# Third attention: three unused products ahead of turning the weights, and a new order of steps

## What was changed

`turn_scaled` first waits until ScalarE has copied out what its bank held two steps before, then makes three unused products into that bank (from the third step of a stream on), and only then waits for the evened-out scores. The turning products overwrite the bank. All four tables of `TURNS` are replaced; that of TensorE is shown, those of the other three engines are replaced in the same manner and are left out.

```diff
--- before.py
+++ after.py
@@ -2971,9 +2971,10 @@
 
         def turn_scaled(j):
             out = turned_of(j)
-            pe.wait_ge(even_ready, j + 1)
             if j >= 2:
                 pe.wait_ge(z_ready, j - 1)
+                spare(pe, w, ps[SCALED + j % 2], 3)
+            pe.wait_ge(even_ready, j + 1)
             wide_rows = flat(e, j)
             for slot, at in enumerate((0, SEQ + REST, FIRST)):
                 pe.transpose(out[:, slot, 0:FIRST], wide_rows[0:FIRST, at:at + 128], w.ident[0:FIRST, 0:FIRST])
@@ -3349,27 +3350,30 @@
 
 TURNS = {
     "tensor": (
-        12, 1, 52, 1, 44, 4, 4, 1, 1, 57, 1, 44, 2, 6, 1, 1, 4, 1, 15, 18, 14, 1, 5, 1, 12, 12, 1, 5, 1, 12,
-        13, 1, 1, 1, 44, 1, 1, 14, 1, 2, 1, 1, 1, 2, 1, 3, 1, 3, 1, 8, 1, 3, 1, 4, 1, 17, 2, 2, 1, 7, 6, 2, 1,
-        1, 1, 1, 1, 1, 1, 1, 8, 1, 6, 3, 2, 4, 1, 23, 7, 1, 1, 1, 11, 6, 1, 1, 1, 1, 1, 8, 1, 2, 1, 3, 6, 1, 3,
-        1, 3, 1, 15, 1, 6, 1, 30, 1, 5, 26, 1, 36, 1, 5, 5, 1, 1, 1, 61, 5, 1, 1, 1, 61, 27, 29,),
+        4, 1, 2, 1, 102, 4, 4, 1, 1, 56, 1, 45, 2, 1, 1, 6, 4, 1, 14, 1, 1, 16, 1, 1, 15, 1, 3, 1, 12, 9, 1, 3,
+        1, 16, 1, 1, 6, 1, 5, 1, 37, 1, 3, 1, 5, 1, 2, 12, 1, 2, 1, 2, 1, 3, 1, 1, 1, 3, 1, 7, 1, 2, 1, 7, 1,
+        15, 2, 1, 1, 9, 6, 2, 1, 1, 1, 1, 1, 1, 1, 1, 7, 1, 2, 1, 5, 1, 1, 1, 1, 1, 1, 26, 5, 1, 6, 1, 5, 1, 3,
+        4, 1, 2, 1, 2, 1, 9, 1, 2, 1, 1, 6, 1, 3, 1, 3, 1, 17, 1, 4, 1, 12, 1, 20, 1, 2, 2, 1, 12, 1, 5, 1, 44,
+        1, 2, 1, 1, 4, 1, 1, 1, 47, 1, 13, 5, 2, 48, 1, 1, 2, 11, 1, 1, 8, 1, 6, 1, 8, 3, 1, 24,),
...
```

More of the change, by code:

```diff
@@ L3351 @@
     "tensor": (
[4 rows of a table removed]
-    "scalar": (
[4 rows of a table removed]
-    "vector": (
[8 rows of a table removed]
[5 rows of a table added]
+    "scalar": (
[5 rows of a table added]
+    "vector": (
[9 rows of a table added]
     "gpsimd": (
-        3, 2, 34, 34, 5, 4, 1, 1, 2, 3, 5, 1, 1, 2, 18, 9, 1, 3, 1, 3, 1, 1, 7, 1, 5, 2, 1, 4, 1, 7, 3, 3, 3,
-        3, 3, 3, 3, 3, 1, 1,),
+        2, 1, 1, 1, 34, 34, 5, 4, 1, 1, 2, 2, 1, 2, 5, 2, 17, 3, 1, 2, 1, 3, 1, 8, 10, 1, 3, 2, 2, 10, 3, 4, 2,
+        3, 3, 1, 2, 3, 2, 1, 1, 2,),
 }
```

## The program it belongs to

```python
def _L3_attn_ref(x, Wq, bq, Wk, bk, Wv, bv, Wo, bo):
    ...
    def qrt_damping(x):
        return jnp.sin(C1 * x) * jnp.exp(-(x * x) / PHI) + jnp.cos(C2 * x)
    ...
    scores = jnp.einsum('bhqd,bhkd->bhqk', q, k) / jnp.float32(math.sqrt(D_K))
    scores = ttt_filter(scores)
    attn = jax.nn.softmax(scores, axis=-1)
    attn = attn * qrt_damping(attn)
    ctx = jnp.einsum('bhqk,bhkd->bhqd', attn, v)
    ctx = ctx.transpose(0, 2, 1, 3).reshape(B, S, D_LATTICE)
    return ctx @ Wo + bo
```

## Where the time went without the edit

| | |
|---|---|
| time, median of 3 runs (range) | 1051.54 us (1049.32 to 1058.79) |
| time of the profiled execution | 1049.35 us |
| its span in the profile | 1047.6 us |
| TensorE busy | 857.2 us, 82% |
| VectorE busy | 761.8 us, 73% |
| ScalarE busy | 446.8 us, 43% |
| chain that ended last | PE 49%, DVE 25%, ACT 6%, issue 4% |
| one steady step of the third attention (from one `keep`, L3214, to the next in the chain of waits, 812.99 to 816.65 us) | 3.66 to 3.67 us |

### Profiler output for the unedited kernel

How to read it: one execution, slowest core, us unless ns; L and a number is a source line. 1 busy time by engine, 2 the same in 40 slices (tenths; PEclk the granted TensorE clock), 3 DMA queues, 4 the chain that set the end, 5 groups by cost and what they waited for, 6 DMA issues and landing times.

```text
span 1047.6 us, 17726 instructions
## 1 busy us (share of the span) xinstructions
PE 857.2 (82%) x6440; PEld 493.9 (47%) x6440; DVE 761.8 (73%) x1826; ACT 446.8 (43%) x993; POOL 156.5 (15%) x182
## 2 busy tenths in 40 slices
PE   3677678799888889889776898899988688886996
PEld 1233234433556657457335376433355335552575
DVE  7886687786576782595487665776589895998575
ACT  1662763311322206316442512332278863898332
POOL 1362262210000202001242520000000000000000
PEclk8798698998989999899888999999995566657598
DMA  7100000000000000000000000000000000000000
GB/s 223 48 1 1 0 1 0 2 0 1 1 1 1 2 2 3 1 2 3 2 0 2 0 2 3 1 1 0 1 2 1 0 1 1 1 1 1 1 8 8
DMA packets 3000, 8.54 MB, mean 8 GB/s; under 512 B 1593, under 2 KB 1593, under 8 KB 2721
## 3 DMA queue, kind: packets, MB, share of 16 engines
q1 hardware_dynamic: 2914, 7.41, 2.4%
HBM read 7.08 MB, written 0.34 MB: 7 GB/s over the span
## 4 chain that ended last, share of the span: by engine, by line
PE 49%; DVE 25%; ACT 6%; issue 4%; POOL 1%; DVEq 0%; ACTq 0%; POOLq 0%
PE banks L1687 3%; PE banks L2759 3%; PE banks L2778 3%; PE banks L619 3%; DVE ffn_maxima L1911 2%; PE banks L1301 2%; PE banks L1971 2%; PE banks L1186 2%; PE banks L1845 1%; PE banks L2950 1%; DVE attn_low L3214 1%; PE banks L1529 1%; DVE attn_e L3232 1%; DVE attn_e L3241 1%; DVE xn L1120 1%
## 5 line engine op out<-in xcount | busy, mean ns | idle before, releaser
L599 POOL TENSOR_TENSOR sums<-sums,neg_half 82x4 f32<-82x4 f32 x44 | 44.8, 1029 | 543.4 <-DVE sums L556 543.4
L732 POOL TENSOR_TENSOR mamba_drive<-mamba_spread_b,mamba_dtx 128x328 f32<-128x328 f32 x64 | 56.6, 890 | 58.3 <-ACT mamba_spread_b L890 28.9
L1015 DVE TENSOR_TENSOR_SCAN mamba_state<-banks,mamba_drive 128x328 f32<-128x328 f32 x64 | 53.5, 836 | 12.1 <-ACT banks L898 5.9
L797 PE MATMUL banks<-mamba_prod,p_embed 128*128 128x328 f32 x128 | 50.5, 481 | 3.9 <-DVE mamba_y L1006 3.3
L1998 ACT ACTIVATE ffn_probs<-banks 82x984 f32<-82x984 f32 x32 | 30.6, 983 | 45.3 <-PE banks L1860 45.0
L619 PE MATMUL banks<-p_embed 128*32 128x256 f32 x168 | 46.4, 400 | 0.8 <-ACT mamba_hid L921 0.5
L1687 PE MATMUL banks<-low,xT 128*82 128x512 f32 x64 | 36.5, 711 | 10.4 <-issue 10.4
L2817 ACT ACTIVATE ffn2b_act<-banks 128x328 f32<-128x328 f32 (+1 forms) x44 | 19.4, 444 | 53.5 <-PE banks L2759 53.5
L1911 DVE TENSOR_REDUCE ffn_maxima<-banks 82x4 f32<-82x328 f32 x64 | 38.6, 660 | 3.8 <-PE banks L1872 3.3
L3329 ACT ACT_TABLE_LOAD x23 | 29.5, 1283 | 27.4 <-DVE ffn_z L1232 12.4
L890 ACT ACTIVATE mamba_spread_b<-banks 128x328 f32<-128x328 f32 x64 | 28.3, 442 | 30.0 <-PE banks L768 30.0
(11 more groups left out here) (438 smaller groups left out, 2311.9 us busy)
## 6 DMA issues: line engine op xcount, KB each, us to landing
p_rest<-p_rest_dram SPq DMA_DIRECT2D x1, 2476.0 KB
low<-p_low_rest_dram SPq DMA_DIRECT2D x1, 1524.5 KB
patches<-p_patches_dram SPq DMA_DIRECT2D x3, 288.0 KB, 3.8
p_pairs<-p_pairs_dram SPq DMA_DIRECT2D x1, 514.0 KB
p_scan<-p_scan_dram SPq DMA_DIRECT2D x1, 419.5 KB
p_narrow_rest<-p_narrow_rest_dram SPq DMA_DIRECT2D x1, 381.0 KB
h<-p_text_dram SPq DMA_DIRECT2D x2, 164.0 KB
out_dram<-h SPq DMA_DIRECT2D x4, 82.0 KB
```

The lines of the kernel that those rows point to most:

```text
L599: pool.tensor_tensor(sums, sums, half, ALU.pow).then_inc(rstd_ready, 1)
L732: pool.tensor_tensor(drive[:, q % 3, :], spread_b[:, q % 3, :], dtx[:, g, :], ALU.mult).then_inc(drive_ready, 1)
L797: pe.matmul(S[:, 0:COLS], w.ident[:, :], prod[:, q % 3, :], start=(q % QG == 0), stop=(q % QG == QG - 1)).then_inc(y_sum, 1)
L1015: dve.tensor_tensor_scan(state[:, q % 3, :], decay_bank(q), drive[:, q % 3, :], 0.0, ALU.mult, ALU.add).then_inc(scanned, 1)
```

## A guess before measuring

VectorE was taken to set the pace where the change acts. Savings on TensorE's chain of waits, 6.5 us a stream, 13 in all, were about halved: 1051.5 - 7 gives 1044.5 us, between 1032 and 1058.

## On the chip

The edit cost 2.0% of the run time.

| | before | after |
|---|---|---|
| median of the executions (range) | 1054.92 us (1049.32 to 1058.79), 4 runs | 1076.46 us (1070.57 to 1078.24), 4 runs |
| span in the profile | 1047.6 us | 1075.1 us |
| mean granted clock of TensorE | 0.862 | 0.874 |

The ratio is 1.0199, with a 95% interval of 1.013 to 1.0267. The time of one and the same kernel varies from execution to execution more than this difference: later on the kernel before took 1047.97 to 1081.76 us in 25 executions and 1044.04 to 1077.43 us in 18. Of all its 47 executions 9 took 1070 us or more; of the changed kernel all 4 did.

The account below looks back on a forecast made before the run.

Parts of the forecast that it names:

- The new order I cost at nothing: All four engines' moved steps: given no cost, since the profile does not price them; said to widen the range both ways.
- The clock rises to 0.8 to 0.9, and the step does not grow: Steps of the third attention: TensorE's clock from 0.50 to about 0.8 to 0.9, step staying 3.67 us, VectorE full.
- The term for the three products of a step: Added products in the third attention's steps: 0.379 us each at the high clock, 1.14 us a step.
- 8 us of weighing and value products behind the steps would become 4: From 842.10 to 850 us: TensorE's low-clock work on the chain of waits falls from 8 us to 4.
- about 5 us while the steps start would become 2.5: Start of the third attention's steps: TensorE's low-clock work on the chain of waits falls from about 5 us to 2.5.
- The named way to a slower kernel: Third attention's steps: clock stays 1.2 GHz, step 5.25 us, 28 steps add 44 us, 1095 us in all; little weight.
- A worse order: No place or size given: moved steps slow the kernel; shares the 0.18 chance of slower by over 1%.

## Afterwards

### Why the prediction was wrong

The forecast was 1044.5 us, between 1032 and 1058; the kernel took 1076.46 us, 2% more than before.

**The main cause is the new order of steps in the early layers.** With the new order and without the products the kernel took 1080.27 us (ratio 1.0221); with the products and the old order the ratio was 0.9972 (0.9915 to 1.0028). With the new order up to the end of the first attention alone it was 1.0157 (1.0055 to 1.0259), and with the new order only from the third attention on, products included, 0.9925 (0.9886 to 0.9965). By the traces the net 27.5 us are lost ahead of the first product of L2759, which is in the last layer ahead of the third attention: 12.3 us in the first attention, 6.5 us by the first product of the second layer (L1186), 5.1 us between the last key and value product of the second attention (L1687) and that first L2759, and 3.6 us in small pieces. In the first attention the traces show the mechanism: TensorE waits 2.48 us for VectorE (2.08 us before), the clock falls from 1.00 to 0.50 for some 30 us, and the stretch from the first to the last product of L1529 (there the values are weighed) takes 79.4 instead of 67.1 us. With unused products in that wait it took 68.7 us and the kernel 1067.56 us.

How far the other pieces belong to the order is seen by comparing all eight traces. The piece behind L1687 follows it: 81.7 to 81.9 us in the three traces with the new order there, 76.6 to 78.0 in the five with the old one. What is lost by the first L1529, where the first attention starts to weigh, follows it too: 5.3 to 8.3 us in the four traces with the new order, 1.0 and 1.2 us in two with the old one, and 3.8 us in the one that started 3.7 us later. The 5.0 us inside the layer of L2759, which the end wins back, do not: from its first to its last product it takes 80.9 to 87.7 us with the old order and 85.9 to 88.0 with the new one. Nor does the fall of the clock towards the end of the first layer follow the order alone. The kernel after has it:

```profile
195.00:200.00 5.00, 4.38 (x40) 3.88 (x40) 2.11 (x5) 1.18 (x4) 1.38 (x2) 0.50 0.00 0
200.00:205.00 5.00, 5.00 (x38) 3.23 (x35) 1.74 (x6) 2.98 (x6) 0.00 (x0) 0.50 0.00 0
205.00:210.00 5.00, 5.00 (x15) 3.10 (x13) 3.67 (x12) 1.71 (x4) 0.36 (x1) 0.51 0.00 0
```

The kernel before has 0.69, 1.00 and 1.00 in these stretches. But the kernel before started 4 us later, and the one with the new order only from the third attention on, fell there too, with the old order.

**"The new order I cost at nothing": this step failed, and it alone reverses the sign.** It was put as an unknown of no size that widens the range. But the profile before already had its chain of waits run over TensorE for 49% of the span, and the replaced tables reorder every layer, the early ones too. The range ended at 1058 us, and the order took the kernel to 1080.27 us.

**The order does not decide it alone.** With the products and the old order, the traced execution lost the clock in the first attention as well, behind the same wait of 2.08 us (L1529 took 82.0 us). The kernel before took 1047.97 to 1081.76 us in one session, so its slowest executions are as slow as the new order's. What differs is how often: 9 of its 47 executions took 1070 us or more, and all 8 of the whole new order with its wait unfilled, with or without the products. Of the eight kernels traced, one execution each, the clock fell in the first attention in the three that have the new order with its wait unfilled, in one of the four with the old order, and not in the one with the wait filled. Why the same wait ends one way or the other is not settled. The Trainium skill ("TensorE: Matmul & The Clock Gate", Part 1) says that the chip watches TensorE's activity in windows that run freely, so that executions of the same kernel warm up at different points. Two executions with the same order around the wait of 2.08 us, one at 1.00 behind it and one at 0.50, agree with that; starting the kernel before some 4 us later did not change its median measurably (ratio 0.999), and no run here varied the phase in finer steps.

**"The clock rises to 0.8 to 0.9, and the step does not grow": right in direction, short in size.** The clock in the steps of the third attention went from 0.50 to 1.00. The step stayed at 3.67 us, as the chain of waits shows for both kernels. VectorE is busy for 25.00 of 25.00 us in the stretch from 825 us. The term for the three products of a step, 1.14 us at the high clock, was too small: it took one record for a product, but each leaves two, and the six take 1.41 us in the chain of waits.

**That 8 us of weighing and value products behind the steps would become 4 failed.** The unused products stand ahead of the turning, and the turning ends before the sines that ScalarE makes next. TensorE then idles until VectorE applies the first weights, and the clock is down again when the weighing starts. The timeline of TensorE in the kernel after (the bracket is the idle time before):

```profile
861.67 0.65 PE L2968 MATMUL banks<-low,xT 128*64 128x256 f32 x4
870.51 0.81 PE L2996 MATMUL banks<-attn_e,attn_vals 100*64 100x164 f32 x4 [8.19 <-DVE attn_e L3261]
871.25 0.81 PE L3000 MATMUL banks<-attn_e,attn_vals_rest 64*64 64x164 f32 x4
```

After 8.19 us of idling a group of four weighing products takes 0.81 us, the same as before the change at that place, and later in the phase 0.50 us, also as before. From the first to the last group of the first stream's weighing it is 28.2 us in both kernels. The wait itself was 5.52 us before: value products that took 2.03 us now take 1.10, and TensorE only arrives earlier.

**That about 5 us while the steps start would become 2.5 was not found.** In the chain of waits of the kernel after, the unused products themselves stand in the start of the steps, 1.41 us twice in each stream:

```profile
813.00 1.41 PE banks L619 x6
...
817.54 1.41 PE banks L619 x6
```

What is left of the forecast gain is nothing measurable. The third attention and what follows it did get shorter, from 293.4 to 288.4 us behind the last product of L2759, but with the new order alone that is 287.2 us, and with the products in the old order 291.4. By one trace each, that puts the gain down to the order in that place and leaves some 2 us or nothing to the products. Traces that are alike there differ by more (282.7 to 289.5 us with the new order), so neither size is sure.

**The named way to a slower kernel did not happen.** It had the clock stay at 1.2 GHz under the added products and the step grow to 5.25 us. It was held unlikely because the profile was said to show no stretch at the low clock in which TensorE hardly idles; but in the second stream's steps, from 908 to 934 us, it was busy for 24.86 of 26.00 us at 0.50. What rules it out is the run itself, with the clock at 1.00 and the step at 3.67 us. "A worse order" had a part of the chance of 0.18 for a slower kernel, without a place or a size, and this is what came.

### What to carry to other kernels

A new order of steps is a change to every layer that it touches. Before costing it at nothing, look for short waits of TensorE just ahead of long dense stretches: a clock that fell there halved TensorE's speed for some 30 us and cost 12.3 us here, where the wait had grown by 0.4 us, and 14.9 us in an execution where it had not grown at all. Lifting the clock in a stretch where another engine sets the pace buys nothing unless the high clock lasts into a stretch in which TensorE is on the chain of waits; here 8.19 us of idling stood between the two. When executions of one kernel spread over 3%, two traces are a sample of one each: count how many executions are slow, compare the stretch in question over all traces, and try the parts of the change alone, with repeated times, before believing a difference.

### What the runs showed of the hardware

Work on TensorE did not bring the clock back quickly. In the first attention the profile shows TensorE busy for 5.00 of 5.00 us in each of the stretches from 335 to 360 us, and the clock stayed at 0.50 throughout. And the same wait of 2.08 us, between the same instructions, was followed by a clock of 1.00 in three traced executions and of 0.50 in a fourth. With the same kernel, the time varied from 1047.97 to 1081.76 us, 3.2%, in one session on one chip with one core.
